# Experts of a Macaron layer: 25 full tiles and 11 tiles of two halves in place of 39 full tiles

**Profile.** The page is one execution under the profiler, slowest core; times in us unless marked ns, Lnnn a source line. Parts: engine busy times, 40 slices in busy tenths (PEclk is TensorE's granted clock), DMA queues, the critical chain, the costliest instruction groups (busy, mean ns, idle before and its releaser), DMA issues. The chain is left out here.

```text
span 1992.4 us, 36431 instructions
## 1 busy us (share of the span) xinstructions
PE 1698.5 (85%) x12528; PEld 1381.0 (69%) x12528; DVE 1581.6 (79%) x4382; ACT 1073.8 (54%) x1937; POOL 967.4 (49%) x1010
## 2 busy tenths in 40 slices
PE   4457899974999999999999999999999966899990
PEld 3336677763778777777777777777777754688770
DVE  7767797765888888988888889898898636688874
ACT  2235677753556556555565554655656524577770
POOL 4876510015544464555546546546554323666661
PEclk9998999996999999999999999999999977999995
DMA  6574567640000010010001001001000003577757
GB/s 216 186 263 137 205 249 257 242 151 12 12 10 9 9 20 18 9 20 18 12 18 20 15 12 23 17 10 20 17 11 13 12 12 148 200 244 238 239 186 266
DMA packets 90512, 188.15 MB, mean 94 GB/s; under 512 B 14893, under 2 KB 52442, under 8 KB 79322
## 3 DMA queue, kind: packets, MB, share of 16 engines
q1 hardware_dynamic: 43434, 126.93, 18.7%
q0 software_dynamic: 33840, 46.17, 8.7%
q10 hardware_dynamic: 13056, 12.72, 1.8%
HBM read 131.08 MB, written 54.69 MB: 93 GB/s over the span
## 5 line engine op out<-in xcount | busy, mean ns | idle before, releaser
L1643 POOL TENSOR_TENSOR at_sc<-at_sc 128x512 f32<-128x512 f32 x128 | 198.1, 1548 | 342.7 <-DVE at_sc L1743 342.4
L569 ACT ACTIVATE f_hid<-f_up_ps,f_w 128x512 f32<-128x512 f32 x312 | 213.5, 688 | 164.3 <-PE f_up_ps L433 138.4
L1735 DVE SCALAR_TENSOR_TENSOR at_qk<-at_exps,at_relus 128x512 f32<-128x512 f32 x256 | 182.7, 715 | 97.2 <-ACT at_relus L1552 93.9
L1743 DVE TENSOR_TENSOR at_sc<-at_s_ps,mask 128x384 f32<-128x384 f32 x512 | 251.6, 549 | 1.1 <-PE at_s_ps L1376 1.1
L973 DVE TENSOR_TENSOR f_hid_lo<-f_hid,f_hid_hi 128x512 fp32r<-128x512 f32 x312 | 209.4, 688 | 13.4 <-ACT f_hid_hi L576 3.2
L2050 POOL DMA_INDIRECT x<-finished_rows,slot x120 | 195.7, 1631 | 29.7 <-issue 29.7
L689 POOL DMA_INDIRECT expert_rows<-f_rows_out,f_dest x156 | 167.0, 1070 | 88.3 <-DVE f_rows_out L1001 50.8
L1616 ACT ACTIVATE raw<-at_num_ps 128x512 f32<-128x512 f32 x128 | 76.1, 595 | 236.9 <-PE at_num_ps L1413 220.7
L672 POOL DMA_INDIRECT sent_rows<-f_xn,slot x144 | 148.6, 1032 | 69.7 <-issue 40.8
L1373 PE MATMUL at_s_ps<-at_qk 64*128 64x256 f32 x1024 | 171.0, 411 | 7.6 <-issue 5.6
L1551 ACT ACTIVATE at_exps<-at_proj_ps 128x512 f32<-128x512 f32 x253 | 152.4, 602 | 36.4 <-PE at_proj_ps L1351 29.7
(11 more groups left out here) (349 smaller groups left out, 4831.0 us busy)
## 6 DMA issues: line engine op xcount, KB each, us to landing
f_w<-split_weights SPq DMA_DIRECT2D x78, 1028.0 KB
f_got<-sent_rows SPq DMA_DIRECT2D x78, 264.0 KB, 4.6
finished_rows<-f_rows_out POOLq DMA_DIRECT2D x39, 256.0 KB, 2.9
split_weights<-f_split SPq DMA_DIRECT2D x8, 1024.0 KB
sent_rows<-f_pads ACTq DMA_DIRECT2D x16, 264.0 KB
x<-in_L_attn_x SPq DMA_DIRECT2D x16, 256.0 KB, 3.9
raw<-in_L_ffn_we SPq DMA_DIRECT2D x16, 256.0 KB
out_x<-x ACTq DMA_DIRECT2D x16, 256.0 KB, 4.5
```

The lines of the kernel that those rows point to most:

```text
L569: A(hid[:, c, :], up_bank(n)[:, :], ACT.Silu, bias=w[:, i % RING_W, 4 * HID + c:4 * HID + c + 1].bitcast(FP32)).then_inc(s_silu, 1)
L1643: g.tensor_tensor(sc[:, n % RING_SC, :, 3, :], sc[:, n % RING_SC, :, 1, :], sc[:, n % RING_SC, :, 2, :], ALU.add).then_inc(s_sum, 1)
L1735: stt(full, exps[:, p % 2, :], 1.0, relus[:, p % 2, :], ALU.min, ALU.add).then_inc(s_phi, 1)
L1743: last = tt(flat(sc[:, (n // 2) % RING_SC, 2 * (n % 2) + half, 0:3, :]), s_ps[2 * (n % 2) + half][:, 0:3 * P], flat(mask[:, :, :]), ALU.mult)
```

**Old kernel.**

| | us |
|---|---|
| time, median of 3 runs (lowest to highest) | 2006.17 (1996.81 to 2009.02) |
| the profiled execution, its own time | 1994.18 |
| its span in the trace | 1992.4 |

**Reference program.**

```python
def _L0_ffn_ref(x, rw1, rb1, rw2, rb2, we1, be1, we2, be2):
    B, T, D, E, H, K = (2, 256, 128, 8, 512, 2)
    xt = x.reshape(b * t, d)
    logits = jax.nn.silu(xt @ rw1 + rb1) @ rw2 + rb2
    _, idx = jax.lax.top_k(logits, K)
    ...                                   # softmax over the two chosen -> w
    h = jax.nn.silu(jnp.einsum('nd,edh->enh', xt, we1) + be1[:, None, :])
    eo = jnp.einsum('enh,ehd->end', h, we2) + be2[:, None, :]
    y = xt + jnp.einsum('ne,end->nd', w, eo)
x = L0_attn_x                             # 32 x 256 tokens
x = x + 0.5 * _L0_ffn_ref(_layernorm(x, axis=-1), ...)
x = x + _L0_attn_ref(_layernorm(x, axis=-1), ...)
x = x + 0.5 * _L0_ffn_ref(_layernorm(x, axis=-1), ...)
```

**Change tried.** The 16384 rows are now covered by 25 full tiles of 512 rows and 22 halves of 256 rows. Two halves make one tile on the engines: each half has its own rows, its own expert and its own weights, and its matmuls and activations work on 256 columns. So there are 36 tiles in place of 39 and 47 sets of weights in place of 39, in the same ring of four. After the certain tiles (7 and 14 in the first phase, 11 in the second) full and paired tiles are mixed evenly. In this last part rows are loaded before the weights of the tile ahead of them. The table has a new part for the halves (`halves`), and the scatter of the results in the second phase handles halves too.

```diff
+HALF = TILE // 2
+FULL = (2 * TOKENS - E * (TILE - 1) + TILE - 1) // TILE
+PAIRED = (2 * TOKENS // HALF + E - 1 - 2 * FULL + 1) // 2
+NTILES = FULL + PAIRED
+HALVES = 2 * PAIRED
...
-    KINDS = 4
+    KINDS = 5
+    goes = [n for _, n in certain] + [FULL]
+    sizes = [n - m for n, m in zip(goes, [0] + goes)]
+    at = sorted([((j + 0.5) / PAIRED, 1, j) for j in range(PAIRED)] +
+                [(j / (FULL - EARLY), 0, j) for j in range(FULL - EARLY)])
+    entries = [[i] for i in range(EARLY)] + [[FULL + 2 * j, FULL + 2 * j + 1] if pair else [EARLY + j] for _, pair, j in at]
+    assert all(len(a) + len(b) < 4 for a, b in zip(entries, entries[1:]))
+    first_weight = [sum(len(x) for x in entries[:i]) for i in range(NTILES)]
+    weight_user = [i for i, x in enumerate(entries) for _ in x]
...
         def back_count(i):
-
-            return back_each * ((NTILES + RING_OUT - 1 - i) // RING_OUT)
+            return back_by(i, NTILES)
+
+        def got_by(i):
+
+            return sum(16 * len(entries[j]) for j in range(i % RING_IN, i + 1, RING_IN))
+
+        def parts(i):
+
+            n = len(entries[i])
+            return [(slice(h * TILE // n, (h + 1) * TILE // n), entries[i][h], (first_weight[i] + h) % RING_W) for h in range(n)]
...
             def load_rows(i):
-                r = sp.value_load(table[0:1, 1, i:i + 1], min_val=0, max_val=SLOTS - TILE)
                 if i >= RING_IN:
                     sp.wait_ge(s_gotT, i - RING_IN + 1)
                     sp.wait_ge(s_dest, PLACED * (i - RING_IN + 1))
-                sp.dma_start(got[:, i % RING_IN, :, :], rows_at(k.sent, r)).then_inc(s_got[i % RING_IN], 16)
+                n = TQ // len(entries[i])
+                for h, entry in enumerate(entries[i]):
+                    r = sp.value_load(table[0:1, 1, entry:entry + 1], min_val=0, max_val=SLOTS - TILE)
+                    sp.dma_start(got[:, i % RING_IN, h * n:(h + 1) * n, :], rows_at(k.sent, r, n)).then_inc(s_got[i % RING_IN], 16)
 
             def load_weights(i):
-                e = sp.value_load(table[0:1, 0, i:i + 1], min_val=0, max_val=E - 1)
-                if i >= RING_W:
-                    sp.wait_ge(s_down, HC * (i - RING_W + 1))
-                    sp.wait_ge(s_outT, i - RING_W + 1)
-                sp.dma_start(w[:, i % RING_W, :].bitcast(FP32),
-                             k.weights[bass.ds(e, 1), :, :].rearrange("e p n -> p (e n)")).then_inc(s_w[i % RING_W], 16)
+                for h, entry in enumerate(entries[i]):
+                    n = first_weight[i] + h
+                    e = sp.value_load(table[0:1, 0, entry:entry + 1], min_val=0, max_val=E - 1)
+                    if n >= RING_W:
+                        sp.wait_ge(s_down, HC * (weight_user[n - RING_W] + 1))
+                        sp.wait_ge(s_outT, weight_user[n - RING_W] + 1)
+                    sp.dma_start(w[:, n % RING_W, :].bitcast(FP32),
+                                 k.weights[bass.ds(e, 1), :, :].rearrange("e p n -> p (e n)")).then_inc(s_w[n % RING_W], 16)
...
+                    if end == NTILES:
+                        if i == first + 1:
+                            sp.wait_ge(s_table, 2 * part + 4)
+                            load_rows(i)
+                        if i + 1 < NTILES:
+                            load_rows(i + 1)
+                        load_weights(i)
+                    else:
+                        load_weights(i)
+                        load_rows(i)
+                    if later and end == NTILES and i % 3 == 0 and i > 15:
...
+                pe.wait_ge(s_got[i % RING_IN], got_by(i))
...
+                    for h in range(len(entries[i])):
+                        n_w = first_weight[i] + h
+                        pe.wait_ge(s_w[n_w % RING_W], 16 * (n_w // RING_W + 1))
                 u, b = up_bank(n), i % 2
-                hi = w[:, i % RING_W, c * P:(c + 1) * P]
-                lo = w[:, i % RING_W, HID + c * P:HID + (c + 1) * P]
-                mm(u[:, :], hi, eT_hi[:, b, :], start=True, stop=False)
-                if t is not None:
-                    logits(2)
-                mm(u[:, :], hi, eT_lo[:, b, :], start=False, stop=False)
-                if t is not None:
-                    logits(3).then_inc(s_logit, 1)
-                mm(u[:, :], lo, eT_hi[:, b, :], start=False, stop=True).then_inc(s_up, 1)
+                for cols, _, at_w in parts(i):
+                    hi = w[:, at_w, c * P:(c + 1) * P]
+                    lo = w[:, at_w, HID + c * P:HID + (c + 1) * P]
+                    mm(u[:, cols], hi, eT_hi[:, b, cols], start=True, stop=False)
+                    if t is not None:
+                        logits(2)
+                    mm(u[:, cols], hi, eT_lo[:, b, cols], start=False, stop=False)
+                    if t is not None:
+                        logits(3).then_inc(s_logit, 1)
+                    last = mm(u[:, cols], lo, eT_hi[:, b, cols], start=False, stop=True)
+                last.then_inc(s_up, 1)
...
-                mm(o[:, :], hi, hid_hi[:, c, :], start=(c == 0), stop=False)
-                if t is not None:
-                    logits(0)
-                mm(o[:, :], hi, hid_lo[:, c, :], start=False, stop=False)
-                if t is not None:
-                    logits(1)
-                mm(o[:, :], lo, hid_hi[:, c, :], start=False, stop=(c == HC - 1)).then_inc(s_down, 1)
+                for cols, _, at_w in parts(i):
+                    hi = w[:, at_w, 2 * HID + c * P:2 * HID + (c + 1) * P]
+                    lo = w[:, at_w, 3 * HID + c * P:3 * HID + (c + 1) * P]
+                    mm(o[:, cols], hi, hid_hi[:, c, cols], start=(c == 0 and cols.start == 0), stop=False, skip_group_check=True)
+                    if t is not None:
+                        logits(0)
+                    mm(o[:, cols], hi, hid_lo[:, c, cols], start=False, stop=False, skip_group_check=True)
+                    if t is not None:
+                        logits(1)
+                    last = mm(o[:, cols], lo, hid_hi[:, c, cols], start=False, stop=(c == HC - 1), skip_group_check=True)
+                last.then_inc(s_down, 1)
...
-                A(hid[:, c, :], up_bank(n)[:, :], ACT.Silu,
-                  bias=w[:, i % RING_W, 4 * HID + c:4 * HID + c + 1].bitcast(FP32)).then_inc(s_silu, 1)
+                for cols, _, at_w in parts(i):
+                    last = A(hid[:, c, cols], up_bank(n)[:, cols], ACT.Silu, bias=w[:, at_w, 4 * HID + c:4 * HID + c + 1].bitcast(FP32))
+                last.then_inc(s_silu, 1)
...
-                A(outT[:, i % 2, :], down_ps[i % 2][:, :], ACT.Identity,
-                  bias=w[:, i % RING_W, 4 * HID + HC:4 * HID + HC + 1].bitcast(FP32)).then_inc(s_outT, 1)
+                for cols, _, at_w in parts(i):
+                    last = A(outT[:, i % 2, cols], down_ps[i % 2][:, cols], ACT.Identity,
+                             bias=w[:, at_w, 4 * HID + HC:4 * HID + HC + 1].bitcast(FP32))
+                last.then_inc(s_outT, 1)
...
-                g.dma_start(k.done[i * TILE:(i + 1) * TILE, :].rearrange("(p q) d -> p (q d)", q=TQ),
-                            rows_out[:, i % RING_OUT, :, :].rearrange("p q d -> p (q d)")).then_inc(s_back[i % RING_OUT], 16)
+                n = TQ // len(entries[i])
+                for h, entry in enumerate(entries[i]):
+                    r = entry * TILE if entry < FULL else FULL * TILE + (entry - FULL) * HALF
+                    g.dma_start(k.done[r:r + n * P, :].rearrange("(p q) d -> p (q d)", q=n),
+                                rows_out[:, i % RING_OUT, h * n:(h + 1) * n, :].rearrange("p q d -> p (q d)")).then_inc(s_back[i % RING_OUT], 16)
...
+            def halves():
+
+                own, b, done = slice(FULL, FULL + HALVES), TAB_HALVES, minus_early[-1]
+                step(b)
+                stt(left[:, :], done[:, 0:E], float(TILE), counts[:, :], ALU.mult, ALU.add).then_inc(s_tab, 1)
+                tt(end_steps[:, :], ends[:, 1:E + 1], ends[:, 0:E], ALU.subtract).then_inc(s_tab, 1)
+                ts(half_rows[:, :], k.half_rows[:, :], early_rows[:, 0:1], None, ALU.add).then_inc(s_tab, 1)
+                step(b + 1)
+                tt(over_half[:, :, :], left[:, :].unsqueeze(2).broadcast_to([P, E, HALVES]),
+                   k.half_fills[:, :].unsqueeze(1).broadcast_to([P, E, HALVES]), ALU.is_gt).then_inc(s_tab, 1)
+                step(b + 4)
+                v.tensor_reduce(n_halves[:, :], over_half[:, :, :], AXIS_X, ALU.add).then_inc(s_tab, 1)
+                step(b + 5)
...
-                    last = ts(is_first[:, :], row[:, :, FIRST], tile_expert[:, i:i + 1], None, ALU.is_equal)
+                    n = TQ // len(entries[i])
+                    for h, entry in enumerate(entries[i]):
+                        own = slice(h * n, (h + 1) * n)
+                        last = ts(is_first[:, own], row[:, own, FIRST], tile_expert[:, entry:entry + 1], None, ALU.is_equal)
...
```

(163 more changed lines are left out.)

44 lines of the change are left out of this document (15 added, 29 removed).

**After the run.** New time over old: 1.0598, so slower.

| | before | after |
|---|---|---|
| time, median (lowest to highest), us | 2002.0 (1996.81 to 2009.02), 10 runs | 2121.93 (2113.12 to 2128.61), 9 runs |
| profiled execution, own time and span, us | 1994.18, 1992.4 | 2120.79, 2119.0 |
| PE busy, us | 1698.5 | 1702.7 |

The ratio is 1.0598 (95% interval 1.0575 to 1.0620): 120 us slower. The forecast was 54 us (2060 us from 2006 us) with an upper bound of 2108 us.

What follows compares the result with a forecast made beforehand. TensorE was taken to set the pace in both expert phases. 2006 us, less 39 for fewer tiles and 4 for earlier rows, plus 97 for 17 stops, gave 2060 us, between 2022 and 2108; slower by over 1% had chance 0.83.

Steps and rivals of the forecast that it cites:

- TensorE needs no more time for a paired tile than for a full one: Both expert phases: 256-column matmuls start 0.12 us apart against 0.23 us for 512, so two halves cost TensorE the same.
- Three tiles fewer in each phase, and rows loaded earlier, take away 43 us: Both expert phases: 6 x 6.44 = 39 us less for tiles, perhaps 4 us more for rows loaded a tile earlier.
- 17 stops, at each paired tile with a paired tile two before it: Second set waits for tile i-2's output: 10 places in first phase, 7 in second, 5.7 us each, 97 us together.
- The other paired tiles don't stop TensorE: Second phase: only 7 of 11 paired tiles stop TensorE; the others have two full tiles ahead and were charged nothing.
- A lower granted clock after these stops could add some 20 us: After the predicted weight stops in both phases: a lower clock could add some 20 us, left out of the sum.
- Halved activations and table work are small and off the path: Activations on half tiles and the work on the table: small, off the path, nothing in the sum.
- More bytes: Each expert phase loads 47 weight sets in place of 39; named as added traffic, with no term in the sum.

**Why the prediction was right in its direction and too small.**

The main cause of the 120 us is a short lead for weights: 17 times TensorE stood still for 6.3 us, 107 us in all, because the second set of a paired tile could only be sent for after the tile two before it had written its output, and after these stops it ran at half clock for some us, which cost 36 us more. With two more slots for weights, and nothing else changed, the slowdown of 6.0% became a gain of 1.35% (1975.2 against 1999.3 us).

Point by point:

- **TensorE needs no more time for a paired tile than for a full one.** Right. Matmuls of 256 columns started 0.12 us apart, and with the stops gone a tile of either kind took 6.5 us, against 6.44 us before.
- **Three tiles fewer in each phase, and rows loaded earlier, take away 43 us.** Right as a size, but only once the rest is out of the way: with six slots for weights and the small table operations of VectorE spread out in place of one block, the kernel was 2.26% faster than the one before, 45 us. How much of it is the tiles (39 us by the forecast) and how much the rows (4 us) was not tested.
- **17 stops, at each paired tile with a paired tile two before it.** Right in cause and in number: ten and seven. The size was 5.7 us each from 1.0 us until the transfer is sent and 4.7 us of transfer; the trace has 1.2 and 5.3 us in the stop that begins at 1895.1 us, and 6.28 us on average, 107 us in place of 97. The 4.7 us were the landing time of 264 KB of rows, used for want of one for the 1028 KB set.
- **The other paired tiles don't stop TensorE.** Wrong by 8 us: where two full tiles lie ahead, the slots for both sets of a paired tile become free at the same moment, one tile earlier. Three such stops took 3.2, 1.2 and 3.6 us, and a fourth of 1.5 us, which the forecast did not have either, stood before a full tile.
- **"A lower granted clock after these stops could add some 20 us."** This was named and left out of the sum, and it is the largest miss. The trace shows transposes at 1.05 us in place of 0.60 us after a stop and a granted clock of 0.79 to 0.86 in the mixed stretches. Filling the stops with matmuls whose results are thrown away brought the clock to 1.00 in the first phase and the ratio to the kernel before from 1.0598 to 1.0418: 36 us, give or take 6, 2 us for each stop.
- **"Halved activations and table work are small and off the path."** Wrong for the table. The small VectorE operations that assign the halves are done in one block between two expert parts, and TensorE waits behind it. With six slots the block took 10.5 us and the wait 8.8 us in the first phase, and doing the operations a few at a time gave 0.9%, 18 us. In the changed kernel, with four slots, the block took 6.2 us and the wait 4.65 us, against 1.85 us at the table of the kernel before; what it cost there in all is not shown. The halved activations cost nothing that the runs show: with the stops gone, tiles of two halves kept the pace of 6.5 us.
- **More bytes.** Right not to be charged: leaving out the second sets altogether (the second halves then have wrong weights) gave 1971.7 us with four slots, in one run, against 1975.2 us for loading them into six.

The sum with the measured sizes: 2002 - 45 + 107 + 10 + 36 = 2110 us, and 2128 us with the 18 us of the table, against 2122 measured. So the whole of the 18 us overshoots by 6 us and some 12 us of the measured time are left for the table. The terms come from pairs of kernels, with some 6 us of uncertainty each, so this can't be told more closely.

The forecast failed in what its sum put at nothing. The half-speed clock after the stops was named and not charged, and it cost 36 us, more than half of the 62 us between 2060 and 2122. The table work was called off the path, and TensorE waited for it; 18 us is its cost with six slots, and its cost in the changed kernel stays open. The longer and the additional stops add 19 us.

**What to carry to other kernels.**

When a step starts to use two slots of a ring, count the ring in steps again: for each load find which earlier step frees its slot, and compare the time from there to first use with the time of a transfer. Charge a stop of TensorE twice, once for its length and once for the half-speed work behind it, here 6.3 and 2 us. With five slots, where the stops were 0.2 to 2.7 us, there was nothing to charge for the clock. A block of tiny operations that nobody needs soon should not stand in one piece on an engine that feeds the matmuls.

**What the runs showed of the hardware.**

- A stop of some 6 us cost 2 us more in the clock, and it took only filler matmuls to keep the clock: 36 us back from 17 x 24 matmuls that compute nothing of use. Stops of up to 2.7 us, in the kernel with five slots, left the granted clock at 1.00 (300 to 400 us and 1750 to 1900 us, in stretches of 50 us).
- The DMA engines carried 351 GB/s at a busy share of 0.95 over 50 us without a single wait of TensorE for weights, where the kernel before had run at about 250 GB/s and 0.70. So by that share traffic was close to its limit in the kernel with six slots, yet not what TensorE waited for.
- The chain of some thirty VectorE operations on at most 176 columns took 10.5 us with six slots for weights and 6.2 us with four. One of the operations takes 0.15 to 0.4 us in both; the difference lies in the gaps, in the longer chain one of 1.9 us and one of 1.0 us among them.
